# The head's last product as plain fp32 in four partition groups, and statistics taken inside the head

### Which function is being tuned?

```python
x = x + _L0_conv_ref(_gn(x), ...)   # coupled map, small nets
x = x + _L1_conv_ref(_gn(x), ...)   # spherical 3x3 convolution
x = x + _L2_conv_ref(_gn(x), ...)   # Fourier layers, then the head
x = x + _L3_conv_ref(_gn(x), ...)   # spherical 3x3 convolution

def _gn(v, G=4, eps=1e-05):
    g = v.reshape(B_, G, C_ // G, H_, W_)
    m = jnp.mean(g, axis=(2, 3, 4), keepdims=True)
    s = jnp.var(g, axis=(2, 3, 4), keepdims=True)
    return ((g - m) / jnp.sqrt(s + eps)).reshape(v.shape)

# end of _L2_conv_ref, after four spectral layers (4 groups of 10 channels):
h = _gswish(_gconv1x1(h, fc1_w, fc1_b), betas[3])   # 4 groups of 32
return _gconv1x1(h, fc2_w, fc2_b)                   # 4 groups of 2
```

### Which lines change?

The last product takes hact and fc2 in plain fp32, without high and low parts. The product of step j of four writes 16 partitions from partition 32j on. The four steps' products for one half s are issued together, half 0 in the third and half 1 in the fourth step after them (n % 4 of 2 and 3), and hact keeps 6 steps in place of 2. GpSimd's subtractions and VectorE's casts are gone; res spans 128 partitions, of which 64 are used, and is cleared once. VectorE adds po, bias and residual in one operation and takes bn_stats of the result, with the two images as even and odd elements; at the head's end the pieces are combined (two masks, own_image and each_image, sum over partitions on TensorE) and the statistics are stored. The stage gn3 is gone.

```diff
-        f2p = ph.sb("f2p", [128, 4, 2, 128], F32R)
-        hact = ph.sb("hact", [128, 2, 2, NB])
-        hpart = [ph.sb(f"hact_{n}", [128, 2, 2, NB], F32R) for n in ("hi", "lo")]
-        res = ph.sb("res", [64, 2, 4, NB])
+        hact = ph.sb("hact", [128, HR, 2, NB])
+        res = ph.sb("res", [128, 2, 4, NB])
...
             @block.gpsimd
             def _(pool):
-                for n in range(NT):
-                    if n >= 2:
-                        pool.wait_ge(p_done, n - 1)
-                    for s in range(2):
-                        pool.wait_ge(f_hi, 2 * n + s + 1)
-                        nc.gpsimd.tensor_tensor(hpart[1][:, n % 2, s, :], hact[:, n % 2, s, :], hpart[0][:, n % 2, s, :].bitcast(F32), ALU.subtract).then_inc(f_lo[s], 1)
+                nc.gpsimd.memset(res[:, :, :, :], 0.0).then_inc(res_blank, 1)
...
-                def project(n):
-                    j, bank = n % 4, n // 4 % 2
-                    if j == 0 and n >= 8:
-                        pe.wait_ge(p_out, n // 4 - 1)
-                    for s in range(2):
-                        pe.wait_ge(f_lo[s], n + 1)
-                        for x in range(2):
-                            mm = nc.tensor.matmul(po[:, bank, :], f2p[:, j, s, :], hpart[x][:, n % 2, s, :],
-                                                  start=j == 0 and s == 0 and x == 0, stop=j == 3 and s == 1 and x == 1)
-                    mm.then_inc(p_done, 1)
+                def project(e, s):
+                    if s == 0:
+                        pe.wait_ge(p_out, e - 1) if e >= 2 else pe.wait_ge(po_blank, 1)
+                    pe.wait_ge(f_act, 2 * (4 * e + 3) + s + 1)
+                    for j in range(4):
+                        mm = nc.tensor.matmul(po[32 * j:32 * j + S2 * C, e % 2, :], f2[:, s, :], hact[:, (4 * e + j) % HR, s, :],
+                                              start=s == 0, stop=s == 1, skip_group_check=True)
+                    if s:
+                        mm.then_inc(p_done, 1)
...
-                    if n >= 4:
-                        project(n - 4)
+                    if n >= 6 and n % 4 >= 2:
+                        project(n // 4 - 1, n % 4 - 2)
...
-                    dve.wait_ge(p_done, 4 * e + 4)
+                    dve.wait_ge(p_done, e + 1)
                     x = res[:, u % 2, e % 4, :]
-                    nc.vector.scalar_tensor_tensor(out=x, in0=po[0:64, e % 2, :], scalar=bcol[:, :], in1=x, op0=ALU.add, op1=ALU.add).then_inc(p_half, 1)
-                    dve.wait_ge(p_half, e + 1)
-                    nc.vector.tensor_tensor(x, po[64:128, e % 2, :], x, ALU.add).then_inc(p_out, 1)
+                    nc.vector.scalar_tensor_tensor(out=x, in0=po[:, e % 2, :], scalar=bcol[:, :], in1=x, op0=ALU.add, op1=ALU.add).then_inc(p_out, 1)
+                    dve.wait_ge(p_out, e + 1)
+                    nc.vector.bn_stats(spread[:, e, :, :].rearrange("p b k -> p (b k)"), x.rearrange("p (m b w) -> p m w b", b=B2, w=W)).then_inc(measured, 1)
...
-                            nc.vector.tensor_copy(hpart[0][:, e % 2, s, :], hact[:, e % 2, s, :]).then_inc(f_hi, 1)
...
+                nc.vector.reduce_sum(part[:, 0, :, :], by_unit(of(1)), AX.X).then_inc(summed, 1)
+                dve.wait_ge(mean_done, 1)
...
+                reciprocal_root(nc, dve, small, pj[:, 1, 0:32], pj[:, 1, 32:64], step, rooted, ready,
...
-    group_norm(nc, "gn3", s["x3"], k, dst_stats=s["stats3"])
```

More of the change, by code:

```diff
@@ L111, in constants @@
     c["gnmask"] = f(((p[:, None] % C) // 2 == (p[None, :] % C) // 2) / (2.0 * H * W))
+    q = np.arange(128)
+    alike = lambda r: (q[:, None] % C // 2 == r[None, :] % C // 2) * (q[:, None] % 32 < 16) / 32.0
+    c["own_image"] = f(alike(q) * (q[:, None] // C % 2 == q[None, :] // C % 2))
+    c["each_image"] = f(np.stack([alike(p) * (q[:, None] // C % 2 == s) for s in range(2)], 1))
     c["gatemask"] = c["gnmask"] * f(p[:, None] >= C)
@@ L210, in laid_out @@
             m2[f, t, t * C + 2 * g:t * C + 2 * g + 2] = inp["L2_conv_fc2_w"][g].T
-    c["fc1"], c["fc2"], c["fc1_b"], c["fc2_b"] = m, m2, col(inp["L2_conv_fc1_b"], 1), col(inp["L2_conv_fc2_b"], 4 * S2)
+    c["fc1"], c["fc2"], c["fc1_b"], c["fc2_b"] = m, m2, col(inp["L2_conv_fc1_b"], 1), z(128, 1)
+    for j in range(4):
+        c["fc2_b"][32 * j:32 * j + S2 * C] = col(inp["L2_conv_fc2_b"], S2)
     return c
@@ L412, in spread_of_rows, with reciprocal_root @@
     nc.vector.scalar_tensor_tensor(out=row_squares, in0=dev, scalar=float(W), in1=row_squares, op0=ALU.mult, op1=ALU.add).then_inc(spread_done, 1)
-def reciprocal_root(nc, dve, small, mean, var, step, rooted, ready):
+def reciprocal_root(nc, dve, small, mean, var, step, rooted, ready, placed=lambda ap: ap, each=lambda ap: ap):
     nc.vector.tensor_scalar(small[:, 0, :], var, 1e-5, None, ALU.add).then_inc(step, 1)
@@ L426, in reciprocal_root @@
     dve.wait_ge(step, 7)
-    nc.vector.tensor_tensor(small[:, 3, :], small[:, 5, :], small[:, 2, :], ALU.mult).then_inc(ready, 1)
-    nc.vector.tensor_copy(small[:, 4, :], mean).then_inc(ready, 1)
+    nc.vector.tensor_tensor(placed(small[:, 3, :]), each(small[:, 5, :]), each(small[:, 2, :]), ALU.mult).then_inc(ready, 1)
+    nc.vector.tensor_copy(placed(small[:, 4, :]), each(mean)).then_inc(ready, 1)
 def coupled_map(nc, k_local, k, xnp, cmp_, sphere):
@@ L1254, in load_unit, with spectral @@
                          unit[:, c0 * H:(c0 + n) * H].rearrange("(q w) f -> w q f", q=4)).then_inc(signal, 16)
-def spectral(nc, k, stats, form, modes, mixed, x2, x3):
+def spectral(nc, k, stats, form, modes, mixed, x2, x3, out_stats):
     with Phase(nc, "spec") as ph:
@@ L1269, in spectral @@
         spectral_layers(nc, k, x2, stats, form, modes, mixed, kept)
-        spectral_head(nc, k, mixed, x2, x3, kept)
+        spectral_head(nc, k, mixed, x2, x3, out_stats, kept)
 def spectral_layers(nc, k, x2, stats, form, modes, mixed, kept):
@@ L1787, in unit_loads, with spectral_head @@
     return 32 * min(UNITS // 2, uses) + 48 * max(0, uses - UNITS // 2)
-def spectral_head(nc, k, mixed, x2, x3, kept):
+def spectral_head(nc, k, mixed, x2, x3, out_stats, kept):
     form_in, chan, cols, wsm, rates, ih, unit_in, stored = (kept[n] for n in ("form_in", "chan", "cols", "wsm", "rates", "ih", "unit_in", "stored"))
     NT = UNITS * NZ
-    RING = 4
+    RING, HR = 4, 6
     FIRST = LAYERS * UNITS
@@ L1804, in spectral_head @@
         f1p = [ph.sb(f"f1_{n}", [CS, 2, 128], F32R) for n in ("hi", "lo")]
-        f2h = ph.sb("f2h", [128, 2, 16], F32R)
-        f2p = ph.sb("f2p", [128, 4, 2, 128], F32R)
-        hact = ph.sb("hact", [128, 2, 2, NB])
-        hpart = [ph.sb(f"hact_{n}", [128, 2, 2, NB], F32R) for n in ("hi", "lo")]
-        res = ph.sb("res", [64, 2, 4, NB])
-        bcol, b1 = ph.sb("bcol", [64, 1]), ph.sb("b1", [128, 1])
+        hact = ph.sb("hact", [128, HR, 2, NB])
+        res = ph.sb("res", [128, 2, 4, NB])
+        bcol, b1 = ph.sb("bcol", [128, 1]), ph.sb("b1", [128, 1])
+        spread = ph.sb("spread", [128, UNITS * 4, B2, 3])
+        own, each = ph.sb("own", [128, 128]), ph.sb("each", [128, S2, 128])
+        part, dev, small = ph.sb("part", [128, 2, B2, UNITS]), ph.sb("dev", [128, 2, B2, UNITS * 4]), ph.sb("small", [128, 6, B])
+        (masks_in, measured, summed, mean_done, pieces, spread_done, var_done, step, rooted, ready, stats_out) = (ph.sem(n) for n in (
+            "masks_in", "measured", "summed", "mean_done", "pieces", "spread_done", "var_done", "step", "rooted", "ready", "stats_out"))
         pj, pz, pw, po = (ph.ps(n, [128, 2, NB]) for n in ("pj", "pz", "pw", "po"))
@@ L1813, in spectral_head @@
         res_in, res_out = [ph.sem("res_in0"), ph.sem("res_in1")], [ph.sem("res_out0"), ph.sem("res_out1")]
-        (j_done, j_out, turned_in, z_done, th_out, tl_out, f_done, f_act, f_hi, p_done, p_half, p_out) = (ph.sem(n) for n in (
-            "j_done", "j_out", "turned_in", "z_done", "th_out", "tl_out", "f_done", "f_act", "f_hi", "p_done", "p_half", "p_out"))
-        f_lo = [ph.sem("f_lo0"), ph.sem("f_lo1")]
+        (j_done, j_out, turned_in, z_done, th_out, tl_out, f_done, f_act, p_done, p_out, res_blank, po_blank) = (ph.sem(n) for n in (
+            "j_done", "j_out", "turned_in", "z_done", "th_out", "tl_out", "f_done", "f_act", "p_done", "p_out", "res_blank", "po_blank"))
         def rows_of(t):
@@ L1837, in load_res @@
                         for j in range(4):
-                            p = 16 * j + C * s
+                            p = 32 * j + C * s
                             sp.dma_start(res[p:p + C, u % 2, :, :].rearrange("p e (m f) -> p (e m) f", m=4), residual(x2, u, s, j)).then_inc(res_in[u % 2], 16)
@@ L1844, in _ @@
                     sp.dma_start(dst, k[src]).then_inc(tables, 16)
+                sp.wait_ge(res_blank, 1)
                 load_res(0)
+                sp.dma_start(own[:, :], k["own_image"]).then_inc(masks_in, 16)
+                sp.dma_start(each[:, :, :], k["each_image"]).then_inc(masks_in, 16)
```

(58 more changed lines are left out.)

### What does the profiler show before the change?

One profiled execution on the slowest core, in us unless ns is written; L12 is line 12 of the kernel. 1 busy time (PEld: TensorE's weight loads), 2 busy tenths in 40 slices (PEclk: granted clock), 3 DMA queues, 4 the chain that ended last, 5 costly groups with the idle time before them and its releaser, 6 DMA issues. The chain is left out here.

```text
span 3096.2 us, 46908 instructions
## 1 busy us (share of the span) xinstructions
PE 2572.4 (83%) x18156; PEld 1994.0 (64%) x18156; DVE 1935.2 (63%) x2352; ACT 1290.9 (42%) x2167; POOL 1026.9 (33%) x1050
## 2 busy tenths in 40 slices
PE   0499999685978768999899989898987599999468
PEld 0144444343655457888888878788886488888345
DVE  4988876674852644346565656564754489898633
ACT  1687777463322321233233322233232377766322
POOL 1988810223621400202020101111111377777310
PEclk9999999897989889999998999998988799999789
DMA  8500002567522354589897989897987553551134
GB/s 185 118 0 26 0 26 47 164 182 165 131 54 79 104 100 131 181 215 234 203 240 194 225 198 216 227 215 222 210 215 194 130 98 71 81 102 21 62 99 105
DMA packets 242226, 423.46 MB, mean 137 GB/s; under 512 B 85930, under 2 KB 188970, under 8 KB 217154
## 3 DMA queue, kind: packets, MB, share of 16 engines
q1 hardware_dynamic: 218011, 381.07, 51.4%
q10 hardware_dynamic: 23520, 34.61, 3.8%
q0 software_dynamic: 496, 5.01, 0.4%
HBM read 252.61 MB, written 166.38 MB: 135 GB/s over the span
## 5 line engine op out<-in xcount | busy, mean ns | idle before, releaser
L1589 ACT ACTIVATE fno_act<-fno_pz 128x320 f32<-128x320 f32 x512 | 220.7, 438 | 722.2 <-PE fno_pz L1505 566.6
L1248 DVE STREAM_TRANSPOSE spec_chan<-spec_form_in 128x1024 f32<-128x1024 f32 x256 | 497.6, 1958 | 8.3 <-PEq L238 8.3
L1452 POOL TENSOR_SCALAR fno_xm<-fno_xm 40x384 f32<-40x384 f32 x96 | 114.3, 1190 | 992.4 <-DMA fno_xm<-scratch_modes 992.4
L1505 PE MATMUL fno_pz<-spec_cols,spec_chan 128*128 128x96 f32 x3072 | 395.7, 289 | 8.4 <-issue 8.4
L1505 PEld LDWEIGHTS fno_pz<-spec_cols,spec_chan 128*128 128x128 f32 x3072 | 380.9, 204 | 23.5 <-issue 19.6
L1879 POOL TENSOR_TENSOR head_hact_lo<-head_hact,head_hact_hi 128x512 fp32r<-128x512 f32 x256 | 343.7, 1366 | 136.6 <-DVE head_hact_hi L2021 136.6
L1535 PE MATMUL fno_pw<-fno_fw,fno_act 128*128 128x96 f32 x2560 | 310.9, 281 | 32.6 <-DVE fno_wfreq L1727 25.0
L1535 PEld LDWEIGHTS fno_pw<-fno_fw,fno_act 128*128 128x128 f32 x2560 | 300.6, 196 | 42.0 <-DVE fno_wfreq L1727 32.9
L611 PE MATMUL cml_acc<-cml_logis,cml_mats 128*128 128x512 f32 x480 | 246.8, 596 | 55.9 <-DVE cml_logis L568 55.9
L613 PE MATMUL cml_acc<-cml_moved,cml_mats 128*128 128x512 f32 x480 | 246.2, 594 | 11.2 <-ACT cml_moved L534 11.2
L1717 DVE COPY spec_cols<-fno_pj 48x512 f32<-48x512 f32 (+1 forms) x150 | 88.3, 604 | 222.2 <-PE fno_pj L1515 190.9
(11 more groups left out here) (224 smaller groups left out, 4806.9 us busy)
## 6 DMA issues: line engine op xcount, KB each, us to landing
scratch_form<-fno_act SPq DMA_DIRECT2D x32, 2560.0 KB
spec_form_in<-scratch_form SPq DMA_DIRECT2D x64, 1024.0 KB
fno_wt<-table_mix_w SPq DMA_DIRECT2D x192, 150.0 KB
fno_coef<-scratch_mixed SPq DMA_DIRECT2D x50, 480.0 KB, 9.4
nca_raw<-scratch_xnp SPq DMA_DIRECT2D x66, 329.7 KB
spec_form_in<-scratch_form SPq DMA_DIRECT2D x32, 512.0 KB
scratch_mixed<-fno_om ACTq DMA_DIRECT2D x96, 160.0 KB
scratch_mixed<-spec_om ACTq DMA_DIRECT2D x96, 160.0 KB
```

Source lines behind the costliest of these rows:

```text
L1248: return nc.vector.transpose(chan[:, to * TR * PIX:(to + 1) * TR * PIX].rearrange("p (h q w) -> p h q w", h=TR, q=4), src)
L1505: mm = nc.tensor.matmul(pz[:, t % 4, m * 96:(m + 1) * 96], left, cols[:, h * CS:h * CS + 96] if layer else wz[:, :], start=m == 0, stop=Tr ...
L1589: nc.scalar.activation(act_b[:, :, 4 * t:4 * t + 4], z, ACT.Silu if n >= UNITS else ACT.Copy).then_inc(a_out, 1)
```

### What were the times without the change?

| | us |
|---|---|
| median of three runs | 3073.56 |
| the profiled execution's own time | 3098.2 |
| its span | 3096.2 |
| TensorE busy | 2572.4 (83%) |
| VectorE busy | 1935.2 (63%) |
| ScalarE busy | 1290.9 (42%) |
| GpSimd busy | 1026.9 (33%) |
| head: first and last start of the last product's matmuls | 2462.8 and 2900.3 |
| gn3: first issue of a load, issue of the store of statistics | 2911.67 and 2948.10 |

### What happened to the run time?

Run time went down by 2.7%.

The changed kernel takes 3006.16 us (median of four runs, 2987.09 to 3010.26); the kernel before took 3077.14 us beside it (3072.54 to 3098.32). The ratio is 0.9729, with a 95% interval from 0.9698 to 0.9760: 2.7% faster, by the ratio 83 us. The two medians themselves lie 71.0 us apart (2.3%), and the two profiled spans 88.1 us; the forecast gain of 26 us is far from each of them. The profiled execution took 3010.26 us with a span of 3008.1 us, against 3096.2 us of before.

The account below looks back on a forecast made before the run. The prediction took TensorE to set the pace in the head's steady stretch; plus 20 us for the last product, minus 38 from last result to sphere, minus 8 at the head's end gave 26 us less, 3047 us, range 2967 to 3088.

Parts of the forecast that it names:

- three terms: Last product on TensorE plus 20 us; first store to sphere's first load minus 38; head's end without GpSimd minus 8.
- how far the products overlap: Last product on TensorE: partial overlap, four products take 2.1 us, two sets 4.3 against 3.7 before; 20 us more.
- full overlap as its other case: Last product on TensorE: all four groups overlap fully, eight products take 1.7 us, head gives back 62 us; near 2965 us.
- The row that was read for it: Profile row of the product alternating between two partition groups: 4608 records in 128.8 us, read as showing groups may overlap.
- the loop's term: Head's steady stretch: the last product's new form costs TensorE 0.6 us more per two sets, times 32, 20 us more.
- TensorE sets the head's pace: Head's steady stretch: TensorE busy all 120 us, so relieving VectorE and GpSimd is worth nothing by itself there.
- measuring inside the loop falls into VectorE's free time: Head's loop: the added measuring fits VectorE's free time (107.47 us busy of 120); no term in the sum.
- the stage and the end of the head: First store of last result to sphere's first load: 48 us to about 10, 38 less; head's end about 8 less.
- the way through GpSimd at the end: End of the head: no longer goes through GpSimd one part after another, about 8 us less.

### Why was the prediction right in direction and wrong in size?

Forecast were 3047 us, 26 us less than before, from three terms; measured were 3006 us, and by the ratio 83 us less. The time lies in the range of 2967 to 3088, but the gain is about three times the forecast one.

**Main cause of the measured outcome.** Two gains of the same size, each 42 to 43 us in the profiled pair. One is on TensorE in the head's loop (437.1 to 394.4 us): four plain fp32 products that write four different 32-partition groups of PSUM run side by side. A set of four costs 1.08 us; with the same products put at full width, one after another, it cost 3.44 us and the kernel took 3155.75 us, slower than before the change. The other is the end of the head and the stage between head and sphere, which read all of x3 back from HBM for its statistics: from the last hidden product to the sphere's first load 57.8 us became 15.7 us.

**Step that failed: how far the products overlap.** A plain fp32 product shows as two records in a profile. The prediction took it that a product's second record waits for its first and that only then the next product starts beside it, five records of 0.43 us, 2.1 us for four products, and from that 20 us more for the head. The trace of the changed kernel shows four records starting together at 2705.2 us and the other four at 2705.6. A set costs 1.08 us, and the head's loop became 42.7 us shorter. With products twice as wide, so in two groups in place of four, a set cost 1.96 us and the loop 55.5 us more, which is two rounds of 0.86 us and a fixed quarter of a microsecond, no stagger. The prediction had named full overlap as its other case, with 1.7 us for eight products and 62 us less: there the mechanism is right and the size too good, since each set also pays about 0.1 us to get in (2705.07 to 2705.17) and 0.1 us to get out, eight products cost 2.2 us, and 32 times (3.7 minus 2.2) is 48 us. Of the 5 us between that and the measured 42.7, 4 stand right behind the sets: the first record after a set is followed by the next after 0.17 us, where it was 0.11 us before the change, and that 61 times. The rest stays open.

On this the Trainium skill, "TensorE: Matmul & The Clock Gate", section "Measured speedup vs the span model", gives 2.38 times for three column groups and says the span grows by only some nanoseconds for each. This case agrees, for four groups and plain fp32: 3.44 to 1.08 us is 3.2 times, two groups give 1.75 times, and the four records that start together do so within 0.02 us. "TensorEngine Tiling (Array Packing)", section "Key Properties", of the same skill says that changing the tiling mode drains TensorE; the 0.1 us on either side of a set, which the full-width kernel does not have (its set starts at 2701.80, exactly 0.23 us after the product before), agrees with that. No run here separates it from other causes, such as the set's first weight load, which starts only with the set (2705.17), where the full-width kernel has it 0.23 us ahead.

**The row that was read for it could not decide.** The product that alternates between two groups of PSUM had 28 ns for each record of 221 ns. Records of full-width products are pipelined too (a 0.40 us record every 0.23 us), so a record longer than its share of the time shows no overlap between groups. If anything the row spoke against one: a full-width plain fp32 record of 512 columns holds TensorE for 0.43 us, which for the 32 columns of that product makes an estimated 27 ns, nearly the 28 ns of the row. It said nothing of a stagger. The prediction filled that hole with a mechanism that no row showed, and the whole sign of the loop's term hung on it.

**Step that held as far as tested: TensorE sets the head's pace, so relief of VectorE and GpSimd is worth nothing by itself.** With the casts and subtractions taken out, the statistics taken inside the loop and the old sixteen products for four steps kept, the loop took 435.6 us against 437.1 before, with VectorE down from 107 to 75 us of 120. The relief without the measurement was not run; TensorE was busy all 120 us of a mid-head window before and here, so there was nothing for it to win.

**Step that held only in company: measuring inside the loop falls into VectorE's free time.** In the changed kernel it does. With the measurement put alone into the kernel before, the loop grew by 26.6 us, from 437.1 to 463.7, and the kernel gained only 12 us (ratio 0.9961). VectorE then went 4.1 us at a time without a cast, GpSimd ran dry for up to 2.9 us, 15 of its subtractions (3 before) took 2.3 to 2.6 us in place of 1.3 to 1.5, and TensorE waited for them. The prediction read free time off an average; what makes its sentence true is that the same change takes away the casts and subtractions and gives hact more buffers. So the parts are not independent. Added in this order they are: measurement +26.6 us in the loop, relief with more buffers -28.1, the products in four groups -41.2, together -42.7.

**Steps that held nearly in size: the stage and the end of the head.** Forecast were 38 us for the stage, from the first store of the last result to the sphere's first load, and 8 us for the way through GpSimd at the end, 46 in all. Measured were 36.1 (48.0 to 11.9 us) and, from the last hidden product to that store, 5.9 (9.7 to 3.8 us), 42.0 in all. With the stage gone and the way through GpSimd kept, the whole took 19.8 us, 38.0 less than the 57.8 before.

### What carries over to other kernels?

Products with few output columns that follow one another on a full TensorE can be given partition groups of their own; what counts is then the number of rounds, and even plain fp32, nearly four times as dear as fp32r for each product here (0.86 against 0.23 us), won over sixteen fp32r products (2.2 against 3.7 us). Collect them into sets, since each set pays about 0.2 us for getting in and out. Before putting work on an engine because its average shows room, look at who waits for it in bursts: here 0.7 us of measuring every four steps cost the loop 26.6 us, through an engine behind it that ran dry and then held up TensorE.

### What did the runs show of the hardware that was not expected?

A plain fp32 product's two records are no obstacle to overlap between partition groups: with four products, four records start together and the other four 0.4 us later, each 0.59 to 0.60 us long, where the records at full width took 0.59 us. So four products reading 512 columns each at the same time did not lengthen them.

A subtraction of 128 x 512 elements on GpSimd took 1.26 to 1.48 us as a rule, but up to 2.6 us in some places where VectorE worked without a break beside it, on casts and a subtraction of its own. It was so 3 times in the loop before the change and 15 times with the measurement alone added to that kernel. No run here shows why.

The stages before the head, whose instructions no kernel here changed, were over, and the first hidden product started, between 2433.8 and 2455.6 us over the six profiled executions. That 22 us is as large as some of the terms above, which is why the loop and the end are compared stretch by stretch and not by total times.
